# Batch 0's projection between the last y sums of a scan, and a new order of work at the start of the experts

## What was changed

`stat`, the tile of squares and of reciprocal roots, moves from `dBu` to the half of `tok` that holds the output tokens, so the first squares of a pass wait for the store. Batch 0's projection is issued in two halves behind the y sums of units 61 and 62, and batch 0's residual, squares, mean and normalization come ahead of batch 1's. After layer 1 the same holds for the final norm and the layer norm. The low halves of the expert weights are made by DVE, not by POOL. The routing of batch 1 and its two shares come between and behind the first expert units; its weights are turned ahead of unit ten and split from unit sixteen on.

```diff
@@ tiles @@
-        stat = [dBu[:, x, :] for x in pair]
+        stat = [tok[:, x, :] for x in pair]
...
@@ POOL, ahead of the expert units @@
-                weights_low("w1", 0)
-                weights_low("w3", 1)
                 for x_ in pair:
                     pool.wait_ge(act_done, at(act_of, p, f"xhi{x_}"))
                     lower(xlo[x_][:, :], h[x_][:, :], xhi[x_][:, :]).then_inc(parts_made, 1)
-                weights_low("w2", 2)
@@ ACT, start of a layer @@
+                    if l == 0:
+                        for x_ in pair:
+                            act.wait_ge(stored[x_], 16 * p + 16)
...
+                    else:
+                        squares(1, h[1][:, :], f"h{l - 1}")
+                        z_out(0)
+                        rstd_of(1, f"ms{l}", f"ln{l}")
+                        act.preload_act_table_set(SILU)
+                        zz_out()
+                        z_out(1)
...
                     scan()
+                    squares(0, h[0][:, :], f"h{l}")
+                    rstd_of(0, f"ms{l + 1}" if l + 1 < NL else "msf", f"ln{l + 1}" if l + 1 < NL else "lnf")
@@ ACT, start of the experts @@
+                act.wait_ge(pe_done, at(pe_of, p, f"out{NL - 1}1"))
+                weights_high("w1", 0)
+                squares(1, h[1][:, :], f"h{NL - 1}")
+                centred_squares(0)
+                weights_high("w3", 1)
+                rstd_of(1, "msf", "lnf")
+                rstd_of(0, "var", "lna")
                 weights_high("w2", 2)
+                centred_squares(1)
+                tokens_high(0)
+                rstd_of(1, "var", "lna")
+                tokens_high(1)
+                second_share(0)
                 act.preload_act_table_set(SILU)
...
                 for i in range(MOE):
+                    if i == 10:
+                        for c in range(NC):
+                            act.wait_ge(pe_done, at(pe_of, p, "combT1" if c else "turned1"))
+                            act.activation(combT[1][:, c * BANK:(c + 1) * BANK], ps[0:E, 2 * c, :], ACT.Copy).then_inc(act_done, 1)
...
+                    if i == 4:
+                        act.preload_act_table_set(LOGEXP)
+                        second_share(1)
+                        act.preload_act_table_set(SILU)
@@ PE, scan @@
+                        if k in (61, 62):
+                            if k == 61:
+
+                                pe.wait_ge(duT_kept, duT_number(p, l, 3) + 1)
+                            project_out(l, 0, k - 61)
@@ PE, start of a layer @@
+                    pe.wait_ge(dve_done, at(dve_of, p, f"xn{l}0"))
+                    project(0, 2, K + 1)
+                    if l > 0:
+                        pe.wait_ge(act_done, at(act_of, p, f"sq{l}1"))
+                        average(1, stat[1])
+                        project(0, 0, K)
+                    pe.wait_ge(dve_done, at(dve_of, p, f"xn{l}1"))
+                    project(1, 2, K + 1)
...
                     scan(l)
-                    project_out(l)
...
+                    pe.wait_ge(act_done, at(act_of, p, f"sq{l + 1}0" if l + 1 < NL else "sqf0"))
+                    pe.wait_ge(dve_done, at(dve_of, p, f"gated{NC - 1}{l}1"))
+                    average(0, stat[0])
+                    for c in range(NC):
+                        project_out(l, 1, c)
@@ PE, experts @@
-                pe.wait_ge(parts_made, p * PARTS + 3)
...
+                logits(0, 0)
+                pe.wait_ge(dve_done, at(dve_of, p, "lg0"))
+                pe.wait_ge(dve_done, at(dve_of, p, "w3lo"))
+                pe.wait_ge(parts_made, p * PARTS + 1)
+                gate_up(0)
+                gate_up(1)
+                logits(1, 5)
...
-                        turn_weights()
+                        pe.wait_ge(dve_done, at(dve_of, p, "lg1"))
+                        turn_weights(0, range(TB), 4)
+                        pe.wait_ge(act_done, at(act_of, p, "combT0"))
...
+                    if i == 10:
+                        pe.wait_ge(dve_done, at(dve_of, p, "comb1"))
+                        turn_weights(1, range(TB // 2), 0)
+                        turn_weights(1, range(TB // 2, TB), 2)
+                        pe.wait_ge(act_done, at(act_of, p, "combT1"))
@@ DVE, end and start of a layer @@
+                        if l > 0 and x_ == 1:
+                            normalize(l, 1)
                         conv(x_, 1, z[x_], "z", "tap")
...
+                    residual(l, 0)
                     gated(len(SCAN) - 1)
-                    residual(l)
...
+                    if l + 1 < NL:
+                        edges()
+                        normalize(l + 1, 0)
+                    else:
+                        final_norm(0)
+                    residual(l, 1)
@@ DVE, experts @@
+                def weights_low(name, a):
+                    dve.wait_ge(act_done, at(act_of, p, f"{name}hi"))
+                    nc.vector.tensor_tensor(w_parts[:, a, 1, :], experts[name], w_parts[:, a, 0, :].bitcast(F32),
+                                            ALU.subtract).then_inc(dve_done, 1)
...
-                SPLIT, LATER = 5, 8
+                SPLIT, LATER = 5, 16
+                weights_low("w1", 0)
+                weights_low("w3", 1)
+                final_norm(1)
+                layer_norm(0)
+                weights_low("w2", 2)
+                route(0, 0)
+                layer_norm(1)
+                shares(0)
+                route(1, 5)
...
+                    if i == 6:
+                        shares(1)
```

More of the change, by code:

```diff
@@ L74, in act_layer @@
     def act_layer(l):
-        return (both(f"sq{l}") + both(f"ln{l}", f"rstd{l}") + both(f"z{l}") + of(0, f"zz{l}", f"conv{l}") + of(1, f"xs{l}")
+        first = (both(f"sq{l}") + both(f"ln{l}", f"rstd{l}") + both(f"z{l}") + of(0, f"zz{l}") if l == 0
+                 else of(1, f"sq{l}") + of(0, f"z{l}") + of(1, f"ln{l}", f"rstd{l}") + of(0, f"zz{l}") + of(1, f"z{l}"))
+        ahead = of(0, f"sq{l + 1}", f"ln{l + 1}", f"rstd{l + 1}") if l + 1 < NL else of(0, "sqf", "lnf", "rstdf")
+        return (first + of(0, f"conv{l}") + of(1, f"xs{l}")
@@ L76, in act_layer @@
                 + of(0, f"gate0{l}", f"gate1{l}") + of(1, f"conv{l}", f"gate0{l}", f"gate1{l}") + of(0, f"xs{l}") + of(1, f"xd{l}") + of(0, f"xd{l}")
                 + of(1, f"abs0{l}", f"abs1{l}", f"exp0{l}", f"log0{l}") + of(1, f"exp1{l}", f"log1{l}")
-                + of(0, f"abs0{l}", f"abs1{l}", f"exp0{l}", f"log0{l}", f"exp1{l}", f"log1{l}"))
+                + of(0, f"abs0{l}", f"abs1{l}", f"exp0{l}", f"log0{l}", f"exp1{l}", f"log1{l}") + ahead)
     def dve_layer(l):
-        return (both(f"xn{l}") + of(0, f"edge0{l}", f"edge1{l}") + both(*[f"tap{k}{l}" for k in range(K)])
-                + of(0, *[f"zztap{k}{l}" for k in range(K)]) + of(1, f"relu0{l}", f"relu1{l}") + of(0, f"relu0{l}", f"relu1{l}")
+        first = both(f"xn{l}") + of(0, f"edge0{l}", f"edge1{l}") + both(*[f"tap{k}{l}" for k in range(K)]) if l == 0 else (
+            of(0, *[f"tap{k}{l}" for k in range(K)]) + of(1, f"xn{l}", *[f"tap{k}{l}" for k in range(K)]))
@@ L83, in dve_layer @@
+        later = of(0, f"edge0{l + 1}", f"edge1{l + 1}", f"xn{l + 1}") if l + 1 < NL else of(0, "normed", "x1")
+        return (first + of(0, *[f"zztap{k}{l}" for k in range(K)]) + of(1, f"relu0{l}", f"relu1{l}") + of(0, f"relu0{l}", f"relu1{l}")
                 + of(0, f"delta0{l}", f"du0{l}", f"delta1{l}", f"du1{l}")
-                + [f"gated{c}{l}{x}" for x in pair for c in range(NC)] + both(f"h{l}"))
+                + [f"gated0{l}0", f"gated1{l}0", f"gated0{l}1", f"h{l}0", f"gated1{l}1"] + later + of(1, f"h{l}"))
@@ L86, in pe_layer @@
     def pe_layer(l):
-        return (both(f"ms{l}") + both(f"z{l}") + of(0, f"zz{l}") + of(1, f"xs{l}") + both(f"res0{l}", f"res1{l}")
+        first = both(f"ms{l}") + both(f"z{l}") + of(0, f"zz{l}") if l == 0 else of(0, f"z{l}") + of(1, f"ms{l}") + of(0, f"zz{l}") + of(1, f"z{l}")
+        ahead = of(0, f"ms{l + 1}") if l + 1 < NL else of(0, "msf")
+        return (first + of(1, f"xs{l}") + both(f"res0{l}", f"res1{l}")
                 + of(1, f"xp{l}") + of(0, f"xp{l}") + of(1, f"dt0{l}", f"dt1{l}") + of(0, f"dt0{l}", f"dt1{l}")
-                + both(f"out{l}"))
+                + of(0, f"out{l}") + ahead + of(1, f"out{l}"))
@@ L91, in program @@
+    routed = ["lg", "max0", "eq0", "cand0", "first0", "pick0", "left", "max1", "eq1", "cand1", "first1", "pick1", "dm"]
+    shared_out = ["rsum", "wt0", "wt1", "share0", "share1", "comb"]
     act_of = order(*both("xT"), *sum((act_layer(l) for l in layers), []),
-                   *both("sqf"), *both("lnf", "rstdf"), "w1hi", "w3hi", *both("sqa"), *both("lna", "rstda"), *both("xhi"), "w2hi", *both("rexp"), *both("combT"),
+                   "w1hi", "sqf1", "sqa0", "w3hi", "lnf1", "rstdf1", "lna0", "rstda0", "w2hi", "sqa1", "xhi0", "lna1", "rstda1", "xhi1", "rexp0",
+                   "combT0", "rexp1", "turned1", "combT1",
@@ L93, in program @@
```

(127 more changed lines are left out.)

22 lines of the change are left out of this document (8 added, 14 removed).

## The computation

```python
for i in range(2):                       # two Mamba layers, x is (4, 1024, 128)
    h = h + mamba_block(rmsnorm(h, norm_w[i]), ...)
a = layernorm(x + rmsnorm(h, norm_f_w))

def mamba_block(x, ...):
    xs, res = split(x @ Wi.T + bi)
    xs = silu(depthwise_conv1d(xs, 5 taps))
    dlt, B, C = split(xs @ Wx.T)
    delta = softplus(dlt @ Wdt.T + bdt)
    y = selective_scan(xs, delta, -exp(A_log), B, C, D)   # 16 states, 1024 steps
    return (y * silu(res)) @ Wo.T + bo

logits = a @ router_w.T + experts_bias
rw, sel = top_k(logits, 2); rw = softmax(rw)              # 8 experts, two a token
eo = silu(a @ w1[e]) * (a @ w3[e])
out = layernorm(a + sum_e cw[e] * (eo @ w2[e]) + shared expert)
```

## Baseline

| what | value |
|---|---|
| median of three runs | 1474.5 us (1473.82 to 1475.0) |
| the profiled execution, its time and its span | 1472.93 us, 1471.1 us |
| PE busy | 1324.0 us, 90% |
| DVE busy | 1129.1 us, 77% |
| ACT busy | 1024.8 us, 70% |
| POOL busy | 909.0 us, 62% |
| chain that ended last, by engine | PE 56%, POOL 24%, DVE 8%, ACT 7%, issue 4% |

### One profiled run, no edit

One profiled execution on the slowest core, in us unless ns is written; L12 is line 12 of the kernel. 1 busy time (PEld: TensorE's weight loads), 2 busy tenths in 40 slices (PEclk: granted clock), 3 DMA queues, 4 the chain that ended last, 5 costly groups with the idle time before them and its releaser, 6 DMA issues.

```text
span 1471.1 us, 16302 instructions
## 1 busy us (share of the span) xinstructions
PE 1324.0 (90%) x5376; PEld 817.8 (56%) x5376; DVE 1129.1 (77%) x1351; ACT 1024.8 (70%) x1784; POOL 909.0 (62%) x574
## 2 busy tenths in 40 slices
PE   5879999978999987999986999999599999789997
PEld 3345655435555536777632565553355555467774
DVE  3589999658999947856554999996599998487563
ACT  3678988467888854555466988875688986555554
POOL 1168888326889845565502888880388888545652
PEclk9989999988999997999998999999799999889998
DMA  5112222012232310000001232320133322000000
GB/s 157 33 50 87 97 90 94 15 33 58 89 96 88 94 36 0 1 1 0 1 29 32 83 90 94 94 72 0 32 86 94 93 87 72 0 1 1 1 1 29
DMA packets 52006, 77.60 MB, mean 53 GB/s; under 512 B 6257, under 2 KB 18514, under 8 KB 51922
## 3 DMA queue, kind: packets, MB, share of 16 engines
q1 hardware_dynamic: 51922, 76.56, 17.4%
HBM read 73.92 MB, written 2.62 MB: 52 GB/s over the span
## 4 chain that ended last, share of the span: by engine, by line
PE 56%; POOL 24%; DVE 8%; ACT 7%; issue 4%; SPq 0%; DMA 0%; POOLq 0%; DVEq 0%; ACTq 0%
POOL hs L429 22%; PE ps L866 19%; PE ps L757 14%; PE ps L709 7%; PE ps L774 3%; PE ps L811 2%; PE ps L789 2%; PE ps L692 2%; PE ps L742 2%; DVE hs L1054 2%; POOL last L425 2%; ACT dBu L464 1%; ACT dBu L466 1%; PE ps L858 1%; PE ps L672 1%
## 5 line engine op out<-in xcount | busy, mean ns | idle before, releaser
L429 POOL TENSOR_TENSOR hs<-hs,work 128x1024 f32<-128x1024 f32 x256 | 607.9, 2376 | 65.4 <-DVE hs L1054 56.6
L757 PE MATMUL ps<-hs,ident 128*128 128x512 f32 x1024 | 491.9, 605 | 15.4 <-POOL hs L429 15.3
L551 ACT ACTIVATE tok<-work,A_s 128x512 f32<-128x512 f32 x512 | 341.6, 714 | 76.5 <-DVE hs L1054 67.4
L540 ACT ACTIVATE dBu<-sp,BT 128x256 f32<-128x256 f32 x768 | 330.9, 494 | 36.0 <-DVE sp L1026 36.0
L709 PEld LDWEIGHTS ps<-ident,dBu 128*128 128x128 f32 x2048 | 239.9, 142 | 143.7 <-issue 115.9
L1054 DVE TENSOR_TENSOR_SCAN hs<-tok,ps 128x512 f32<-128x512 f32 x256 | 298.3, 1207 | 25.6 <-PE ps L709 17.5
L1054 DVE TENSOR_TENSOR_SCAN hs<-tok,last,ps 128x512 f32<-128x512 f32 x256 | 313.4, 1266 | 5.1 <-PE ps L709 4.6
L709 PE MATMUL ps<-ident,dBu 128*128 128x128 f32 x2048 | 268.2, 274 | 12.9 <-ACT dBu L540 11.3
L434 POOL TENSOR_TENSOR glo<-dBu,ghi 128x512 fp32r<-128x512 f32 x144 | 189.3, 1315 | 143.4 <-ACT ghi L607 143.4
L757 PEld LDWEIGHTS ps<-hs,ident 128*128 128x128 f32 x1024 | 177.1, 191 | 167.2 <-issue 134.5
L866 PE MATMUL ps<-xhi,w_parts 128*128 128x512 f32 x576 | 195.6, 421 | 2.5 <-ACT dBu L615 2.2
(11 more groups left out here) (146 smaller groups left out, 1249.6 us busy)
## 6 DMA issues: line engine op xcount, KB each, us to landing
work<-C_rows SPq DMA_DIRECT2D x256, 256.0 KB, 3.1
tok<-in_L_attn_x SPq DMA_DIRECT2D x4, 512.0 KB, 5.3
w_s<-in_L_ffn_w SPq DMA_DIRECT2D x2, 1024.0 KB, 9.0
out<-tok SPq DMA_DIRECT2D x4, 512.0 KB, 3.4
dBu<-in_L_attn_in_proj_w SPq DMA_DIRECT2D x1, 512.0 KB
C_rows<-hs SPq DMA_DIRECT2D x8, 64.0 KB, 1.9
w_s<-in_L_ffn_sw SPq DMA_DIRECT2D x3, 128.0 KB, 4.4
dBu<-in_L_attn_out_proj_w SPq DMA_DIRECT2D x1, 256.0 KB
```

The source lines that it names most:

```text
L429: nc.gpsimd.tensor_tensor(slot(hC, k), slot(hs, k), Cn[:, k % DEEP, :].unsqueeze(1).broadcast_to([P, HF, BANK]), ALU.mult).then_inc(hC_rea ...
L540: act.activation(dBu[:, k % DEEP, b * HF * P:(b + 1) * HF * P], duT[x_][c][:, b // 2, b % 2, :], ACT.Copy, scale=BT[:, x_, c * BLOCKS + b, ...
L551: act.activation(slot(dA, k)[:, f, :], delta[x_][:, f, c * BANK:(c + 1) * BANK], ACT.Exp, scale=A_s[:, l, f, n:n + 1]).then_inc(dA_ready, 1)
L757: ins = nc.tensor.matmul(ps[:, 2 + f, :], ident[:, :], slot(hC, k)[:, f, :], start=False, stop=n == N - 1)
```

## A guess before measuring

It took the scan as paced by GpSimd, and the passage's end and the expert loop as set by TensorE. Sum: 1474.5 + 5.2 (passages) - 0.6 (experts) = 1479 us, range 1471 to 1485.

## Timing with the edit

The kernel now needs 0.94% more time.

The change makes the kernel slower: 1488.55 us (1486.87 to 1488.67, four runs) against 1474.16 us (1473.30 to 1475.00, four runs) for the kernel before. The ratio is 1.0094, 95% interval 1.0078 to 1.0110.

The account below looks back on a forecast made before the run.

Parts of the forecast that it names:

- the experts: Start of the experts and their loop together: net 0.3 us gained, twice 0.6 us.
- the passage from layer 0 to layer 1: Batch 1 normalized behind batch 0's taps, xs matmuls at 293.2 instead of 290.58: 2.6 us lost, twice 5.2.
- the later start of the last sum: Passage: half of batch 0's 7.03 us projection goes before the last y sum, which starts about 1.8 us later.
- The start of the experts: First spread of routing weights near 575.3 instead of 578.80: 3.5 us gained.
- The routing step of 5.01 us: Start of the experts: low halves on GpSimd held it 5.01 us; no GpSimd pass of that length is left.
- The expert loop: Given back after the first spread: 2.5 us at unit ten and perhaps 0.7 us at unit four.
- two table loads: Expert loop, unit four: two loads of 1.28 us cost perhaps 0.7 us.
- The turn at unit ten: Expert loop: TensorE turns 1.7 us and waits for two copies, 2.5 us in a loop it bounds.
- The squares in the output tile: Squares in the output buffer wait for its store; said to cost almost nothing.
- The strongest rival: Batch 1's late normalization absorbed by later waits, experts' 3.5 us stay, twice: 1468 us; chance of faster 0.19.

## Review

### Why the prediction was wrong

It forecast 1479 us, 0.3% slower, with at most 1485; the kernel took 1488.55. The direction was right, and so was the order of work that it named for the loss between the layers. Four terms of the sum were mis-sized, and the experts, put at a net gain of 0.6 us for both passes, lost 4.8.

1. Main cause: in the passage from layer 0 to layer 1, VectorE takes batch 1's normalization behind batch 0's five convolution taps, TensorE goes idle for it, and its clock falls. Of the 15.6 us between the traces 9.7 stand there. The prediction named this order and put it at 2.6 us a passage. It cost 5.50 and 4.21 us. With that one instruction moved ahead of the taps the kernel took 1478.76 us, 9.8 less, and the whole passage put back as it was gave 1479.22, no less. The order alone gave about what was forecast: 5.50 less 3.1, and 4.21 less 1.8, is 2.4 twice. The term that was left out is the clock. TensorE stood idle for 4.51 us, and behind that the granted clock was 0.50: batch 1's input projection (z) took 3.78 us where the kernel before takes 3.70 for twice as many matmuls (1.85), and the next twenty matmuls (xs) 9.78 instead of 8.59 on the chain of waits, together 3.1 us; in the second pass 2.97 and 9.29, together 1.8. In the kernel before the longest gap of TensorE in this stretch is 1.37 us, with the clock at 1.00 throughout. A third and a fourth passage with this order, in a run that changed only the tile of layer 0's squares, lost 4.90 and 4.01 us, 2.5 and 1.6 of it through the clock: again 2.4 for the order. The Trainium skill, "TensorE: Matmul & The Clock Gate", section "What's actually happening", has the two levels, 1.2 and 2.4 GHz, with the slow one as the default that activity lifts; the trace agrees, with 3.78 us against 1.85 for the same matmuls. A forecast that sees an engine go idle has to price what that engine does next as well. One step of the working came out by luck: half of 7.03 us less twice 0.6 us of idle time is 2.3, not the 1.8 us that it gave for the later start of the last sum; measured were 1.75.

2. The start of the experts was put at 3.5 us gained a pass; it was 2.1 and 2.3. The routing step of 5.01 us that the low halves on GpSimd had held fell to 0.23 as forecast. But the sum took it that no such hold is left. GpSimd still makes the low tokens, and with batch 1's steps moved behind batch 0's, its second pass of 2.35 us began 0.05 us ahead of the first step of batch 0's shares (a token's two routing weights), an operation on 8 columns, which then took 2.32 us; the shares stand on the way to the matmul that first spreads the routing weights. In the kernel before, with GpSimd idle, the same operation took 0.17 us. The Trainium skill, "SBUF — State Buffer", section "Who interferes with whom", says that a VectorE operation of this kind (tensor_scalar) can take, in a two-port mode, the port pair that it shares with GpSimd, and that the later one then blocks fully; the trace agrees, as the operation ended 0.02 us behind GpSimd's. The hold is 2.15 us and the miss 1.2 to 1.4, so other steps came out better than forecast; no run took the hold away, and its price is read from the trace alone.

3. The expert loop was put at 3.2 us given back a pass, of it 2.5 at unit ten and 0.7 for two table loads; it was 4.4 and 4.8. The turn at unit ten cost 1.9 and the loads 0.9, near enough; what the sum left out is that batch 1's shares now stand on VectorE at unit six, and cost 1.6. They took 2.64 us there and 1.27 in the kernel before, as two of their steps ran longer beside GpSimd's low halves. In the loop of the kernel before TensorE had no idle time, so whatever makes it wait there is lost in full: from one spread to the next 4.34 us became 5.24, 5.93 and 6.24. With the second exponential, the shares and the turn of batch 1 back ahead of the loop the kernel took 1482.43 us, some 6 us less.

4. The squares in the output tile were said to cost almost nothing. ScalarE waited 0.67 and 0.43 us for the stores, and the second pass reached its xs matmuls 2.25 us later. With the wait taken away alone 0.87 us came back, in one execution; the rest is a slower clock of the averages (5.18 us, before 3.70), which stayed and whose cause is open. With the wait taken away together with the two orders put back, nothing came back: the xs matmuls stood 2.9 us later than before.

The strongest rival, that batch 1's late normalization would be absorbed by later waits, did not come about: from there TensorE's matmuls set the end of the stage, as the prediction said. With the normalization ahead of the taps, batch 1's routing ahead of the loop and the squares in their old tile, all together, the kernel took 1474.95 us beside 1474.92 before: the early projection itself, which gives batch 0 its lead, is worth nothing where the stage waits for batch 1.

### What to carry to other kernels

Where two batches go through a stage side by side, giving one the lead helps only if the other's short steps do not come to stand behind the leader's long ones: look at each in-order queue for a 1 us step that the busiest engine waits for behind 6 us that it does not. Price an idle stretch of TensorE with the matmuls that follow it, since the clock can fall behind it. Work moved from a stage that waits into a loop that one engine bounds is paid there as far as it makes that engine wait: here 5.0 us a pass, for 3.2 us gained in the stage.

### What the runs showed of the hardware that was not expected

The granted clock does not follow from the idle time just ahead alone. Behind the same 4.51 us of idle time in the same instructions, z took 3.78 us in the first passage and 2.97 in the second; in the run that changed only the tile of layer 0's squares it took 3.78 and 3.48. Where the second pass starts, the averages took 3.70 us in the kernel before and 5.40 with the squares in their old tile, behind the same turn and the same 2.14 us of idle time. With the three edits together the clock was down to 0.59 in that turn already, though no gap of TensorE between the centring and the turn was longer than 1.83 us. The Trainium skill, "TensorE: Matmul & The Clock Gate", section "What's actually happening", calls the monitor's window free-running, so that the moment of a change depends on where the matmuls fall in its course; these runs agree with that, and none of them tests it. A loss through the clock is therefore forecast as a range, in these four passages 1.6 to 3.1 us for one gap.
